# Query stacks placed by TensorE instead of through DRAM, and own-slot attentions over 66 rows instead of 97, in an eight-core decoder kernel

## What was changed

There are two parts. In layer 0 the query stacks of slots 0 and 1 are made on the core: 16 matmuls with a selection matrix (a new constant of 384 columns, loaded with the rest of the small weights) put the halves into their rows in PSUM, and two ScalarE copies carry them to SBUF. Only slots 2 to 7 go through DRAM, rotated and split late in step -1. The keys of slots 0 and 1 are stacked right behind their write. Step -1 now mixes the 12 maxima of slot 0 with the preparation of slot 2 and is ordered by a list of its own. The norm ahead of it gets clock-keeping matmuls. In the own-slot attentions the shift moves to row 64 and the mask to row 65, so that the score matmuls read 66 rows; the DMA of zeros is gone, and the second attention's loads wait until layer 1 is done.

```diff
+X0_HEAD = "T0 T1 T2|N0||K0 R0|H0|K1 R1|H1|K2 R2|Q0|DG0|SH0|Q1|H2"
+HEAD_MAXIMA = (0, 2, 2, 2, 1, 1, 1, 1, 2, 0, 0, 0, 0)
...
-STACKO, MASKROW = 4 * RO, 64
+STACKO, OSHIFT, MASKROW = 4 * RO, 64, 65
...
+        CLOCK = {"l0x": (5, 6, 3, 8), "l0f_2": (6, 4, 2, 14), "l0f_3": (4, 6, 2, 12), "l1a": (7, 4, 2, 8), "l1a_2": (7, 14, 2, 9),
...
         def x0_sp(sp):
-            stack_keys(sp, 0)
...
                 if b == -1:
-                    sp.wait_ge(sem("pool_ready"), 1)
-                    for n, cols in enumerate((slice(0, S), slice(S, T))):
-
-                        sp.wait_ge(sem("x0_split"), n + 2)
-                        sp.dma_start(qscr[:, :, cols], QH[:, :, cols]).then_inc(sem("scratch_out"), 16)
-                        sp.wait_ge(sem("scratch_out"), 16 * (n + 2))
-                        stack_queries(n)
-                        if n == 0:
-                            load_ctxt(sp, 3)
-                            stack_keys(sp, 1)
-                    load_ctx(sp, 3)
+                    load_ctxt(sp, 3)
+                    sp.wait_ge(sem("x0_split"), 4)
+                    sp.dma_start(qscr[:, :, 2 * S:T], QH[:, :, 2 * S:T]).then_inc(sem("scratch_out"), 16)
+                    sp.wait_ge(sem("scratch_out"), 16 * 2)
...
+        QUERY_ROWS = w("query_rows").bitcast(f16)
 
         def x0_pe(pe):
             norm_pe(pe, "l0x", X, x_is(1))
             normed(pe, "l0x")
-            for n, cols in enumerate((slice(0, S), slice(S, T))):
+            for n, cols in enumerate((slice(0, 2 * S), slice(2 * S, T))):
                 mm(PS[:, QUERY_BANKS[n][0], cols], w("l0x_q"), Y[:, cols]).then_inc(sem("x0_ends"), 1)
                 mm(PS[:, QUERY_BANKS[n][1], cols], w("l0x_qr"), Y[:, cols]).then_inc(sem("x0_ends"), 1)
-            read = {n: ("x0_split", 2 if n < 2 else 1) for n in (0, 1, 2, 5)}
-            read[7] = "g_copied", 2
+            read = {0: ("x0_split", 2), 1: ("q_stacked", 2), 2: ("q_stacked", 2), 5: ("x0_split", 1), 7: ("g_copied", 2)}
+            for c in (0, 1):
+                prep_pe(pe, "G", 2, c, 7, read)
+            pe.wait_ge(sem("rest_in"), 16)
+            pe.wait_ge(sem("x0_split"), 2)
+            for g in range(G0):
+                for h in range(2):
+                    at_, rows_ = (g % 2 * 2 + h) * 2 * S, (g * 2 + h) * 96
+                    for x, (r0, r1) in enumerate(((0, 64), (64, 96))):
+                        last = mm(PS[r0:r1, 1 + g // 2, at_:at_ + 2 * S], QUERY_ROWS[:, rows_ + r0:rows_ + r1],
+                                  QH[:, x, 0:2 * S])
+            last.then_inc(sem("x0_ends"), 1)
+            for c in (2, 3):
+                prep_pe(pe, "G", 2, c, 7, read)
...
                     if c == 0:
-                        pe.wait_ge(sem(f"q_in{u1}"), 16 * 6 * ((b + 1) // 2 + 1))
+                        if b + 1 < 2:
+                            pe.wait_ge(sem("q_stacked"), b + 2)
+                        else:
+                            pe.wait_ge(sem(f"q_in{u1}"), 16 * 6 * ((b + 1) // 2))
...
+                if b == 0:
+                    pe.wait_ge(sem("x0_split"), 3)
...
+            act.wait_ge(sem("x0_ends"), 5)
+            for slot in range(2):
+                A.activation(QUERY_STACKS[slot][0:STACK0].rearrange("p (a x t) -> p a x t", a=2, x=4)[:, :, :, 0:S],
+                             PS[0:STACK0, 1:3, 0:T].rearrange("p a (x s t) -> p a x s t", x=4, s=2)[:, :, :, slot, :],
+                             ACT.Copy).then_inc(sem("q_stacked"), 1)
...
+            def rotate(first, end, turned_):
...
+                if first:
+                    dve.sem_inc(sem("x0_split"), 1)
+
+            def halve(first, end, turned_):
+
+                cols = slice(first * S, end * S)
+                link(dve, "dve_chain", V.tensor_tensor(Z[:, cols], Z[:, cols], turned_[:, cols], ALU.add))
                 link(dve, "dve_chain", V.tensor_copy(QH[:, 0, cols], Z[:, cols]))
                 V.tensor_tensor(QH[:, 1, cols], Z[:, cols], QH[:, 0, cols], ALU.subtract).then_inc(sem("x0_split"), 1)
...
+                        if kind == "Q" and c == 0:
+                            rotate(2, B, UM)
+                        if kind == "Q" and c == 1:
+                            halve(2, B, UM)
...
-            queries(0, 1)
+            rotate(0, 2, XC)
+            halve(0, 2, XC)
...
                 if o == 0:
                     sp.wait_ge(sem("own_k_out"), 32)
+                else:
+                    sp.wait_ge(*x_is(6))
                 for n in range(4):
                     sp.dma_start(kso(o)[RO * n:RO * (n + 1)],
                                  kscr[o, :, n % 2, :].rearrange("(g p) n -> p g n", p=RO)).then_inc(sem(f"own_k_in{o}"), 16)
-                sp.dma_start(kso(o)[MASKROW + 1:SHIFTROW], bc(pads[0:1, :].unsqueeze(1), SHIFTROW - MASKROW - 1, GO, SK)
-                             ).then_inc(sem(f"own_k_in{o}"), 16)
-                sp.dma_start(kso(o)[SHIFTROW:SHIFTROW + 1], bc(pads[1:2, :].unsqueeze(1), 1, GO, SK)
+                sp.dma_start(kso(o)[OSHIFT:OSHIFT + 1], bc(pads.unsqueeze(1), 1, GO, SK)
...
-                link(pool, "pool_chain", G.memset(QS[64:65, u, :], BIG))
+                link(pool, "pool_chain", G.memset(QS[OSHIFT:MASKROW + 1, u, :], BIG))
+                link(pool, "pool_chain", G.memset(QS[OSHIFT:OSHIFT + 1, u, :], 0.0))
...
-                              kso(o, SHIFTROW + 1)[:, g, j * KP:(j + 1) * KP], qso(o)[0:SHIFTROW + 1, g, :, 0:S])
+                              kso(o, MASKROW + 1)[:, g, j * KP:(j + 1) * KP], qso(o)[0:MASKROW + 1, g, :, 0:S])
...
-            pe.wait_ge(sem(f"own_k_in{o}"), 16 * 7)
+            pe.wait_ge(sem(f"own_k_in{o}"), 16 * 6)
...
             load_ctxt(sp, 2)
+            sp.wait_ge(sem("pool_ready"), 1)
+            sp.wait_ge(sem("scratch_out"), 16)
+            stack_keys(sp, 0)
             keep_keys(sp, 1)
             load_ctx(sp, 2)
-            sp.wait_ge(sem("scratch_out"), 16)
+            stack_keys(sp, 1)
```

More of the change, by code:

```diff
@@ L277, in keep_clock @@
                 mm(PS[:, n, 0:256].rearrange("p (a n) -> p a n", a=2), IDH[:, :], bc(IDH[:, :].unsqueeze(1), 128, 2, 128))
-        CLOCK = {"l0f_2": (6, 4, 2, 14), "l0f_3": (4, 6, 2, 12), "l1a": (7, 4, 2, 8), "l1a_2": (7, 14, 2, 9),
+        CLOCK = {"l0x": (5, 6, 3, 8), "l0f_2": (6, 4, 2, 14), "l0f_3": (4, 6, 2, 12), "l1a": (7, 4, 2, 8), "l1a_2": (7, 14, 2, 9),
                  "l1x": (5, 5, 2, 9), "l1f": (5, 5, 2, 9), "l2a": (5, 12, 3, 6), "l2x": (1, 4, 3, 7), "l2f": (1, 8, 3, 7),
@@ L488, in l0a_pool @@
                         link(pool, "pool_chain", G.memset(ap[96:97], ONE_ONE))
+                    link(pool, "pool_chain", G.memset(SEL96[:, OSHIFT:OSHIFT + 1], 1.0))
                     G.memset(SEL96[:, 96:97], 1.0).then_inc(sem("pool_ready"), 1)
@@ L770, in lead0 @@
                 return plan
[L771 to L774, removed]
+            ends = [sum(HEAD_MAXIMA[:s]) for s in range(len(HEAD_MAXIMA) + 1)]
+            return [(range(ends[s], ends[s + 1]), [(use[:-1], int(use[-1])) for use in uses.split()])
+                    for s, uses in enumerate(X0_HEAD.split("|"))]
         def stack_keys(sp, slot):
@@ L826, in step @@
                     stack_keys(sp, b + 3)
-                if b == 3:
-                    load_ctx(sp, 4)
+                if b in (-1, 3):
+                    load_ctx(sp, 3 if b < 0 else 4)
                 if b == 5:
@@ L959, in x0_dve @@
         def x0_dve(dve):
+            dve.wait_ge(sem("v_copied"), 3)
+            link(dve, "dve_chain", V.memset(PS[:, 6, :], 0.0))
             norm_dve(dve, "l0x", X, Y[:, :])
             normed(dve, "l0x")
-            def queries(first, end):
+            def rotate(first, end, turned_):
                 cols, n = slice(first * S, end * S), end - first
@@ L975, in queries @@
                 dve.wait_ge(sem("x0_ends"), 4 if first else 2)
-                link(dve, "dve_chain", V.tensor_tensor(by_slot(XC[:, cols]), by_slot(turned), by_token(1), ALU.mult))
+                link(dve, "dve_chain", V.tensor_tensor(by_slot(turned_[:, cols]), by_slot(turned), by_token(1), ALU.mult))
                 dve.wait_ge(sem("dve_chain"), last)
-                link(dve, "dve_chain", V.tensor_tensor(Z[:, cols], Z[:, cols], XC[:, cols], ALU.add))
+                if first:
[3 more added lines that the diff above has]
+                link(dve, "dve_chain", V.tensor_tensor(Z[:, cols], Z[:, cols], turned_[:, cols], ALU.add))
                 link(dve, "dve_chain", V.tensor_copy(QH[:, 0, cols], Z[:, cols]))
@@ L989, in step @@
                 for m, (maxima, other) in enumerate(lead0(b, DVE_LATE)):
-                    if b < 0 and m == KJ + 1:
-                        queries(1, B)
                     if m == LAG and b > 0:
@@ L1018, in step @@
                                             ).then_inc(sem("dg_ready"), 1)
-            dve.wait_ge(sem("v_copied"), 3)
-            link(dve, "dve_chain", V.memset(PS[:, 6, :], 0.0))
-            queries(0, 1)
```

(22 more changed lines are left out.)

## What the kernel has to compute

```python
x = x + _L0_attn_ref(_layernorm(x), ...)
x = x + _L0_xattn_ref(_layernorm(x), ctx_1024, Wq, Wkv, Wout)    # all slots
...
x = x + _L2_xattn_ref(_layernorm(x), ctx_1024, mask, ...)        # own slot
...
x = x + _L3_xattn_ref(_layernorm(x), ctx_1024, ctx_1024, mask, ...)

def _L0_xattn_ref(x, xmel, Wq, Wkv, Wout):
    q = (x @ Wq.T).reshape(B, T, H, D)
    kv = (xmel @ Wkv.T).reshape(B, S, 2, H, D)
    q = _rope(q, jnp.arange(T))
    k = _rope(kv[:, :, 0], jnp.arange(S))
    v = kv[:, :, 1]
    ...

def _L2_xattn_ref(hidden_states, context, attention_mask, ...):
    q, k, v = ...                                    # 16 heads of 8
    scores = jnp.einsum('bhqd,bhkd->bhqk', q, k) / jnp.sqrt(jnp.float32(HD))
    scores = jnp.where(mask, -jnp.inf, scores)
    probs = jax.nn.softmax(scores, axis=-1)
    ctx = jnp.einsum('bhqk,bhkd->bhqd', probs, v)
```

## Baseline

| what | value |
| --- | --- |
| time, median of 3 runs | 657.29 us (651.04 to 667.74) |
| the profiled execution | 650.5 us, span 648.7 us |
| PE, VectorE, ScalarE, GpSimd busy | 86%, 55%, 51%, 25% |
| granted TensorE clock, mean of a core | 0.904 to 0.920 |
| spans of the eight cores | 639.5 to 648.7 us |
| chain that ended last | PE 49%, DVE 23%, DMA 8%, ACT 8%, SyncE's queue 6% |

### One profiled run, no edit

How to read it: one execution, slowest core, us unless ns; L and a number is a source line. 1 busy time by engine, 2 the same in 40 slices (tenths; PEclk the granted TensorE clock), 3 DMA queues, 4 the chain that set the end, 5 groups by cost and what they waited for, 6 DMA issues and landing times.

```text
span 648.7 us, 14074 instructions; the slowest of 8 cores (639.5 to 648.7 us)
## 1 busy us (share of the span) xinstructions
PE 561.0 (86%) x5950; PEld 365.9 (56%) x5950; DVE 357.8 (55%) x688; ACT 332.0 (51%) x628; POOL 161.8 (25%) x133
## 2 busy tenths in 40 slices
PE   3979987769999999899988789988788997799897
PEld 2334765326576667676466553435575785466566
DVE  1498433765876665313479624764573473453563
ACT  2122455124556655457856517996246464177373
POOL 1593323513555659103000010000135500000000
PEclk9987688858999999799979697999899989699998
DMA  8510136355676556711000010004520808000000
GB/s 256 191 48 2 48 95 129 101 146 147 191 212 223 153 153 160 192 61 48 1 2 2 1 33 1 2 0 151 207 96 1 100 29 101 26 30 9 1 3 3
DMA packets 15974, 54.40 MB, mean 84 GB/s; under 512 B 5678, under 2 KB 5934, under 8 KB 14632
## 3 DMA queue, kind: packets, MB, share of 16 engines
q1 hardware_dynamic: 15912, 53.51, 30.2%
HBM read 45.56 MB, written 7.94 MB: 82 GB/s over the span
## 4 chain that ended last, share of the span: by engine, by line
PE 49%; DVE 23%; DMA 8%; ACT 8%; SPq 6%; issue 5%; POOL 1%; ACTq 0%; DVEq 0%; POOLq 0%
PE PS L253 47%; SPq L1551 4%; DMA KS<-mask_rows_dram 4%; DVE MX L997 3%; DMA q_halves<-QH 2%; DVE KS L700 2%; DMA W<-small 2%; DVE MX L2128 2%; ACT R L1345 1%; ACT R L1353 1%; PE PS L1305 1%; ACT RS L317 1%; DVE WB L1095 1%; ACT KS L1151 1%; SPq L803 1%
## 5 line engine op out<-in xcount | busy, mean ns | idle before, releaser
L997 DVE TENSOR_REDUCE MX<-PS 128x1 f32<-128x500 f32 x96 | 60.2, 673 | 22.6 <-PE PS L253 21.8
L253 PE MATMUL PS<-IDH 128*128 128x256 f16 x487 | 66.8, 281 | 0.0
L253 PE MATMUL PS<-KS,QS 96*128 96x500 f16 (+1 forms) x120 | 48.2, 431 | 16.2 <-DMA KS<-mask_rows_dram 6.8
L253 PEld LDWEIGHTS PS<-IDH 128*128 128x128 f16 x487 | 48.1, 103 | 11.7 <-issue 3.9
L253 PEld LDWEIGHTS PS<-QS,KS 97*125 97x125 f16 x480 | 45.7, 145 | 14.4 <-issue 3.5
L253 PE MATMUL PS<-QS,KS 97*125 97x112 f16 x480 | 50.3, 229 | 0.7 <-ACT QS L942 0.7
L710 POOL TENSOR_TENSOR KS<-KS 128x500 f32<-128x500 f32 x24 | 29.8, 1242 | 76.6 <-DVE KS L700 76.6
L253 PE MATMUL PS<-QS,WB 128*128 128x448 f16 (+1 forms) x240 | 46.2, 310 | 0.0
L253 PE MATMUL PS<-KS 56*64 56x56 f32 (+3 forms) x616 | 33.6, 251 | 9.5 <-DVE KS L1667 2.3
L253 PEld LDWEIGHTS PS<-KS 64*64 64x64 f32 (+3 forms) x616 | 31.1, 162 | 16.9 <-ACT KS L1376 5.2
L700 DVE TENSOR_TENSOR KS<-PS,KS 128x500 f32<-128x500 f32 x48 | 30.3, 669 | 15.1 <-PE PS L253 14.9
(11 more groups left out here) (366 smaller groups left out, 1176.8 us busy)
## 6 DMA issues: line engine op xcount, KB each, us to landing
KS<-k_halves SPq DMA_DIRECT2D x26, 375.0 KB, 6.8
k_halves<-R SPq DMA_DIRECT2D x10, 750.0 KB, 4.1
R<-ctxt SPq DMA_DIRECT2D x9, 750.0 KB, 9.2
R<-ctx SPq DMA_DIRECT2D x8, 750.0 KB
WB<-big SPq DMA_DIRECT2D x4, 1024.0 KB, 15.2
WB<-big SPq DMA_DIRECT2D x2, 1536.0 KB, 10.0
W<-small SPq DMA_DIRECT2D x1, 2280.5 KB, 12.3
WB<-k_halves SPq DMA_DIRECT2D x6, 375.0 KB, 5.6
```

The source lines that it names most:

```text
L253: return PE.matmul(out_, l, r, start=start, stop=stop, skip_group_check=skip)
L997: V.tensor_reduce(MX[:, u1, c:c + 1], PS[:, MAX_BANKS[c % len(MAX_BANKS)], 0:500], AX.X, ALU.max).then_inc(sem("m_done"), 1)
```

## Forecast, written ahead of the run

Two DMA waits without TensorE work to hide them were taken as the bound; 6 us from the head plus 8 us own-slot made 14 us, so near 637 us as profiled, 641 as a median, range 631 to 650.

## Timing with the edit

Change in run time: -0.88%.

The changed kernel takes 649.31 us (median of 20 runs, 644.69 to 665.0) against 657.93 us before (20 runs). The ratio is 0.9912, with a 95% interval of 0.9883 to 0.994: about 6 us faster, where 14 us of stage time had been summed up. The medians in this document are over all executions and the ratios leave out those in which one die ran longer at a lower clock, so a ratio can differ from the quotient of two medians.

A forecast was written before the change was run, and what follows sets the result against it.

The forecast's parts named there:

- 14 us of stage time: Whole kernel: about 6 us from layer 0's cross-attention head plus 8 us from the first own-slot attention, 2.1% of 650.5 us.
- the head of layer 0's cross-attention, forecast to gain 6 us: Start of layer 0's cross-attention: earlier maxima, less about 5 us taken back, gain about 6 us, slot 1's wait included.
- the placing costs about 3 us: Cross-attention head: 16 short matmuls and two copies cost about 3 us, so maxima start near 117 instead of 128.
- the old wait for DRAM: Cross-attention head: slot 0's queries leave for DRAM at 115.72 us, its first maximum is reduced at 128.25, 12.5 us later.
- mixing key products and maxima: Cross-attention head: slot 2's six key products between 12 reductions, with query rotation and bubbles, take back about 5 us.
- the second wait of 2 us: Cross-attention head: slot 1's maxima wait again, 2.0 us, until 141.41; its removal is included in the 6 us gain.
- the keys of the first own-slot attention land in time without the zeros: First own-slot attention: without the zeros keys land well before 549, saving a 6.0 us wait and 1.5 to 2 us of clock.
- 66 rows in place of 97: Own-slot attentions: score matmuls reading 66 rows instead of 97 stream the same columns, so no gain.
- The way that could have made it slower: Layer 0's cross-attention: slot 2's keys miss step 1 and following steps by about 7 us, costing 21 us, about 660.

## Afterwards

### Why the prediction was right about the own-slot part and wrong about the head

The change gained about 6 us (ratio 0.9912) because only one of its two parts pays: the own-slot part gains 8.1 us, and the head of layer 0's cross-attention, forecast to gain 6 us, loses 3.5 us up to slot 1's scores (means over the eight cores). The head lost because the matmuls that now place the queries in their rows, and were to start at once, stood on TensorE behind other products that waited 4.8 us for a load. With the own-slot part alone the ratio to the time before was 0.9845 (0.973 to 0.996), with the head part alone 0.9985 (0.9933 to 1.0036).

- **That the placing costs about 3 us, so that the maxima start near 117 us instead of 128: this step failed.** It counted 16 matmuls and two copies. Of the work that had stood inside the old wait for DRAM the forecast charged only the six products that make slot 2's keys. The 24 Gram products of slot 2's context (a step of the same key preparation) stood there too, at 121.85 us, and cost nothing; the new code puts 12 of them ahead of the placing and 12 behind it, and the sum left them and their load out. Now TensorE waits 4.8 us in the mean for that load. The first half of the products then takes 2.7 us, the placing 3.3 and the second half 2.5, most of it at the lower clock: on core 4, whose wait is 6.3 us, the granted clock is 0.50 from 120 to 134 us, where 12 products take 2.90 us instead of 1.58 on core 0, whose wait is 2.65 us. On core 4 the queries are split at 114.15 us and their placing begins at 123.19. First maximum behind the query split: 13.5 us, against 11.4 by the old way through DRAM.
- **What shows it:** with the Gram products moved behind the first maxima and nothing else changed, the first maximum came 3.9 us behind the split, slot 0's scores 6.1 us sooner after it, and the kernel took 641.42 us, ratio 0.9777 (0.9687 to 0.9866). That this is the forecast time of the change itself is in part luck: the head then gains 2.8 us to slot 1's scores, not 6, as the Gram products cost 3.5 us between the maxima, and 2.4 us come from a shorter last step of the layer, which no sum held. With the stacking of slot 1's keys held back until the context had landed, the wait fell from 4.8 to 0.8 us and the scores came 6.0 us earlier. The part of the change that stacks keys at once made the load late on which its other part had come to wait.
- **That mixing key products and maxima takes back about 5 us: right.** First maximum to slot 0's scores went from 10.4 to 15.2 us.
- **That the second wait of 2 us, for slot 1's queries, goes: right.** Slot 0's scores to slot 1's went from 19.4 to 17.3 us.
- **That the keys of the first own-slot attention land in time without the zeros, worth 6 us and another 1.5 to 2 us of clock: right in what it gains, its reason open in part.** The wait fell by 6.7 us, and the stage behind it by 1.4 us, its 16 clock matmuls from 3.24 to 1.91 us on the slowest cores. But the change also holds back the second attention's key loads, which before were issued while the zeros were still moving, and no run shows what taking out the zeros gains without that.
- **That 66 rows in place of 97 gain nothing by themselves: right.** The first four score matmuls took 0.44 us before and after.
- **The way that could have made it slower, slot 2's keys missing step 1, did not come:** slot 1's scores to slot 2's took 18.9 us, and 18.5 with the old head.
- **Left out of the sum, in its favour:** the queries are split 1.3 us sooner after self-attention. The norm with its clock matmuls and the query products isn't faster (5.3 us, against 5.0 before); the five VectorE operations behind it, now on two slots, take 1.33 us instead of 2.91. Before, GpSimd multiplied beside them on every core, and two of them took about four times as long as now, when GpSimd is idle there; that GpSimd is the reason is not tested. From the slowest core of the kernel before:

```profile
112.04 3.31 POOL L707 TENSOR_TENSOR WB<-R,WB 128x500 f16<-128x500 f32 x3 [10.62 <-ACT WB L681]
113.34 0.99 DVE L978 TENSOR_TENSOR Z<-Z,XC 128x56 f32<-128x56 f32 x1
114.37 1.03 DVE L979 CAST QH<-Z 128x56 f16<-128x56 f32 x1
```

- **Also left out, in its favour:** slot 7's scores start 15.5 us after slot 6's, against 18.0 before and 18.1 with the old head beside the own-slot part, as a pause of TensorE there is gone. Nothing shows why.
- The sum itself has a slip: 14 us less than the median of 657.29 us is 643 us, not 641.

Why two cores of the changed kernel ran layer 0 at a granted clock of 0.83 from 155 to 265 us of the profiled execution stays open; the head part alone, with the same head, ran at 0.98 to 1.00.

### What to carry to other kernels

When a round trip is taken off the path, list everything that stood inside its wait, and look where the new program order puts each piece: what was free there may now stand before something, and one late operand then holds up what follows: here the placing began 9 us after its operands were there (core 4). Ask of each load that the piece needs what is now issued beside it, for an earlier start of one transfer can be a later landing of another (here about 5 us). An order of the work that puts the piece with a late operand behind the short critical one (here the Gram products behind the first maxima, which brought slot 0's scores 6.1 us forward) is worth trying before anything is made faster.

### What the runs showed of the hardware

**Two transfers on few DMA engines.** The zeros, 726.6 KB into 31 partitions, moved at about 26 GB/s with 6.6% of the 16 engines busy, the share of one. From the DMA view of the kernel before, 516 to 530 us, in slices:

```profile
GB/s 9 17 26 26 26 49 26 26 26 26 17 26 26 26 26 73 26 26 26 26 26 26 26 26 17 26 26 26 26 26 26 26 26 73 26 26 26 26 17 26
DMA packets 120, 0.38 MB, mean 27 GB/s; under 512 B 3, under 2 KB 3, under 8 KB 117
...
q1 hardware_dynamic: 117, 0.34, 6.6%
```

The context load goes to 125 partitions. In the kernel with slot 1's keys held back, where it mostly has the queue to itself (core 4, 104 to 112 us), about 3 tenths of the engines are busy at some 120 GB/s:

```profile
DMA  2532412232322332232223323222322323220000
GB/s 120 91 121 90 121 60 90 121 122 123 154 123 92 154 154 123 123 154 123 123 123 154 154 92 154 123 123 123 154 123 123 154 123 154 92 92 31 31 31 0
DMA packets 158, 0.91 MB, mean 113 GB/s; under 512 B 10, under 2 KB 10, under 8 KB 158
```

The Trainium skill's page "DMA: Bandwidth & Descriptors", in the section "Why a DMA increments its semaphore by 16 and not by 1", says that a transfer is split over the largest number of engines, up to 16, that divides the slowest dimension of both its sides; by that 31 rows get one engine and 125 rows five. These rows agree with both: 6.6% is about one engine of 16, and 3 tenths about five.

**A later transfer slowed an earlier one.** In the changed kernel the context load was issued 4.4 to 5.9 us before the stacking of slot 1's keys and still landed some 5 us later for it (16.0 us behind its issue in the mean, against 10.9 with the stacking held back).

**The clock after a wait.** In the windows of core 4 of the changed kernel (stretch, its length, busy time and instructions of PE, PEld, DVE, ACT and POOL, then the granted clock, DMA share and GB/s), TensorE is idle from 114 to 120.3 us, and the clock is at its lower level, 1.2 GHz, in the stretches behind:

```profile
114.00:120.30 6.30, 0.08 (x1) 0.00 (x0) 0.15 (x1) 0.00 (x0) 0.00 (x0) 0.84 0.59 107
120.30:126.70 6.40, 6.34 (x28) 4.49 (x28) 0.00 (x0) 0.00 (x0) 0.00 (x0) 0.50 0.03 11
126.70:129.50 2.80, 2.80 (x14) 2.73 (x14) 0.00 (x0) 2.49 (x5) 1.07 (x1) 0.50 0.00 0
```

The Trainium skill's page "TensorE: Matmul & The Clock Gate", in the section "What's actually happening", describes a gate that halves the clock when the engine has been idle; this trace agrees, with 0.50 behind the wait. On core 0, which waited 2.65 us, the clock stayed at its upper level and the placing took 2.63 us; on core 3, which waited 2.71 us, it took 3.59 us at 0.50. So the wait was paid twice on most cores: 4.8 us of waiting in the mean, and the placing alone 3.3 us where it took 2.6 on every core with the Gram products moved behind the first maxima.
